# More unused products around the tile table, images 12 and 13 combined beside the last tiles, and two transfers on other queues

## The diff under test

TensorE does 90 unused products instead of 50 while VectorE makes the table, 56 instead of 30 behind the table's transposes, and 20 new ones ahead of the second tile's step. VectorE sums images 12 and 13 in the tail's fourth and fifth steps, and these images are transposed and added in three chunks in the fifth to seventh, like the groups before them; image 14 is summed in the seventh step too, into another buffer. ScalarE issues the store of images 10 and 11 (the sixth pair), at step 112, and SyncE issues the reads of the rest, which ScalarE issued after its loop.

```diff
--- before.py
+++ after.py
@@ -185,7 +185,7 @@
         one_sum = lambda flat: flat[:, 0:MAIN_ROWS].rearrange("p (t d) -> p t d", t=TPI)
         squares = sq_sq2[:, :, :].rearrange("p k n -> p (k n)")
         last_yin = [one_in(squares), one_in(idle)]
-        last_ysum = [ysum[:, 0, :, :], one_sum(idle[:, 2 * MAIN_ROWS:])]
+        last_ysum = [yin[:, 0, 0, :, :], one_sum(idle[:, 2 * MAIN_ROWS:])]
         last_ob = [squares[:, 0:MAIN_ROWS], idle[:, 3 * MAIN_ROWS:4 * MAIN_ROWS]]
         rest_at = 4 * MAIN_ROWS
         yre = idle[:, rest_at:rest_at + TOP * RTILES * P].rearrange("p (k t d) -> p k t d", k=TOP, t=RTILES)
@@ -213,7 +213,7 @@
         xTP = pair[0][:, 0, 0:2 * P].rearrange("p (h n) -> p h n", h=2)
         upP = [pair[1], pair[2]]
         groupP = pair[0][:, 1, :]
-        groupP7 = [pair[n][:, :, :].rearrange("p b n -> p (b n)")[:, 0:MAIN_ROWS] for n in (1, 2)]
+        lastP = pair[1][:, :, :].rearrange("p b n -> p (b n)")[:, 0:MAIN_ROWS]
         restP = pair[0][:, 0, 2 * P:4 * P]
         yP = [pair[3][:, k, 0:2 * P].rearrange("p (h n) -> p h n", h=2) for k in range(2)]
 
@@ -247,7 +247,6 @@
         y_in, ysum_done, yT_done, o_done, stored = [sem(s) for s in ("y_in", "ysum_done", "yT_done", "o_done", "stored")]
         rest_in, rsum_done, rT_done, rest_done, last_stored = [sem(s) for s in (
             "rest_in", "rsum_done", "rT_done", "rest_done", "last_stored")]
-        real_done = sem("real_done")
         last_in = sems("last_in", GROUP)
         early_pe, early_step, used_early, ones_set = [sem(s) for s in ("early_pe", "early_step", "used_early", "ones_set")]
 
@@ -420,15 +419,16 @@
             last = [sp.value_load(last_at[0:1, u:u + 1], min_val=32 * (TOP * TOKENS // PAIR // SLOTS),
                                   max_val=32 * (PAIRS // SLOTS + 1)) for u in range(SLOTS)]
             fetch(GROUPS - 2, False)
-            store(GROUPS - 3)
 
             for u in range(SLOTS):
                 sp.wait_ge(y_out[u], 32 * len(range(u, NEXT_TO_LAST, SLOTS)))
             fetch_rows(last_yin[0], (BATCH - 2) * MAIN_ROWS, 1, last_in[0])
             for u in range(SLOTS):
                 sp.wait_ge(y_out[u], last[u])
-            sp.sem_inc(real_done, 1)
             fetch_rows(last_yin[1], (BATCH - 1) * MAIN_ROWS, 1, last_in[1])
+            for k in range(TOP):
+                sp.dma_start(yre[:, k, :, :], result[k * TOKENS + MAIN:k * TOKENS + TOKENS, :]
+                             .rearrange("(t p) d -> p t d", p=P)).then_inc(rest_in, 16)
 
             store(GROUPS - 2)
             sp.wait_ge(rest_done, 1)
@@ -634,6 +634,10 @@
             act.wait_ge(w_in, 16 * 3)
 
             def pair_step(s, g, u, loop, expert, m):
+                if not loop and s == PAIRS - 1:
+                    act.wait_ge(o_done, 3 * (GROUPS - 2))
+                    act.dma_start(out.rearrange("b c h w -> c b (h w)")[:, BATCH - 6:BATCH - 4, 0:MAIN_ROWS], ob
+                                  ).then_inc(stored, 16)
                 if loop or s < PAIRS:
 
                     a.copy(wup_hi[:, u % 2, :], w01[:, bass.ds(expert[u], 1), :, :].rearrange("p o a m -> p (o a m)")
@@ -657,10 +661,6 @@
             over_pairs(act, pair_step, lambda g, loop: load_table(mybir.EngineType.Activation, 1, g, loop))
             pair_step(PAIRS + LAG, (PAIRS + LAG) // SLOTS, (PAIRS + LAG) % SLOTS, False, None, None)
 
-            act.wait_ge(real_done, 1)
-            for k in range(TOP):
-                act.dma_start(yre[:, k, :, :], result[k * TOKENS + MAIN:k * TOKENS + TOKENS, :]
-                              .rearrange("(t p) d -> p t d", p=P)).then_inc(rest_in, 16)
             act.wait_ge(rest_done, 2)
             act.dma_start(out.rearrange("b c h w -> c b (h w)")[:, :, MAIN_ROWS:],
                           obr.rearrange("p (b n) -> p b n", n=REST)).then_inc(last_stored, 16)
@@ -1017,13 +1017,19 @@
 
             def combine(m, u, loop):
 
-                if not loop and m == GROUPS - 2 and u < 3:
-                    add_chunk(m - 1, u, loop)
+                if not loop and m == GROUPS - 2:
+                    if u < 3:
+                        add_chunk(m - 1, u, loop)
+                    elif u < 5:
+                        sum_rows(m, u - 3, loop)
+                    if u == 6:
+                        dve.wait_ge(last_in[0], 16 * TOP)
+                        v.tensor_tensor(last_ysum[0], last_yin[0][:, 0, :, :], last_yin[0][:, 1, :, :], ALU.add
+                                        ).then_inc(rsum_done, 1)
+                    if u > 3:
+                        add_chunk(m, u - 4, loop)
                 elif (loop or 1 <= m < GROUPS - 2) and u in (0, 2, 4):
                     add_chunk(m - 1, u // 2, loop)
-                elif not loop and m == GROUPS - 2:
-                    if u >= 5:
-                        sum_rows(m, u - 5, loop)
                 elif u >= SLOTS - 2:
                     sum_rows(m, u - (SLOTS - 2), loop)
 
@@ -1049,17 +1055,10 @@
             over_pairs(dve, pair_step, lambda g, loop: load_table(mybir.EngineType.DVE, 1, g, loop))
 
 
-            dve.wait_ge(stored, 16 * (GROUPS - 2))
-            for i in range(GROUP):
-                dve.wait_ge(yT_done, 3 * (GROUPS - 2) + 1 + i)
-                v.tensor_tensor(ob[:, i, :], groupP7[i], xres[:, BATCH - 4 + i, 0:MAIN_ROWS], ALU.add
-                                ).then_inc(o_done, 1 + i)
-            dve.wait_ge(last_in[0], 16 * TOP)
-            v.tensor_tensor(last_ysum[0], last_yin[0][:, 0, :, :], last_yin[0][:, 1, :, :], ALU.add).then_inc(rsum_done, 1)
+            dve.wait_ge(rT_done, 1)
+            v.tensor_tensor(last_ob[0], lastP, xres[:, BATCH - 2, 0:MAIN_ROWS], ALU.add).then_inc(rest_done, 1)
             dve.wait_ge(rest_in, 16 * TOP)
             v.tensor_tensor(yrs, yre[:, 0, :, :], yre[:, 1, :, :], ALU.add).then_inc(rsum_done, 1)
-            dve.wait_ge(rT_done, 1)
-            v.tensor_tensor(last_ob[0], groupP7[0], xres[:, BATCH - 2, 0:MAIN_ROWS], ALU.add).then_inc(rest_done, 1)
             dve.wait_ge(last_in[1], 16 * TOP)
             for t in (0, TPI // 2):
                 part = slice(t, t + TPI // 2)
@@ -1076,10 +1075,10 @@
         @block.tensor
         def _(pe):
             t_ = nc.tensor
-            def keep_busy(n, at=3):
+            def keep_busy(n, at=3, bank=0):
 
                 for _ in range(n):
-                    t_.matmul(pair[at][:, 0, 0:P], ones_bf[:, :], ones_bf[:, :], start=True, stop=True)
+                    t_.matmul(pair[at][:, bank, 0:P], ones_bf[:, :], ones_bf[:, :], start=True, stop=True)
 
             pe.wait_ge(ones_set, 1)
             keep_busy(26)
@@ -1212,12 +1211,12 @@
             pe.wait_ge(used_early, 2)
             t_.matmul(pair[1][:, 0, 0:COUNTS * EXPERTS], ones_bf[:, :], useds[:, 1:BATCH + 2:GROUP, :], start=True, stop=True
                       ).then_inc(cnt_pe, 1)
-            keep_busy(50, 0)
+            keep_busy(90, 0)
             pe.wait_ge(cnt_dve, 1)
             for k in range(2):
                 ins = t_.matmul(pair[2][0:1, k, 0:P], tv[:, 4 + k:5 + k], ident[:, :], start=True, stop=True)
             ins.then_inc(tbl_pe, 1)
-            keep_busy(30, 0)
+            keep_busy(56, 0)
             pe.wait_ge(tbl_done, 1)
             pe.wait_ge(w_in, 16 * 3)
 
@@ -1231,12 +1230,17 @@
                 ins.then_inc(yT_done, 1)
 
             def combine(m, u, loop):
-                if not loop and m == GROUPS - 2 and u < 3:
-                    chunk(m - 1, u, loop)
+                if not loop and m == GROUPS - 2:
+                    if u < 3:
+                        chunk(m - 1, u, loop)
+                    elif u > 3:
+                        chunk(m, u - 4, loop)
                 elif (loop or 1 <= m < GROUPS - 2) and u in (0, 2, 4):
                     chunk(m - 1, u // 2, loop)
 
             def pair_step(s, g, u, loop, expert, m):
+                if not loop and s == 1:
+                    keep_busy(20, 0, 1)
                 if loop or 1 <= s <= PAIRS:
                     pe.wait_ge(xT_done, s)
                 if loop or s < PAIRS:
@@ -1269,18 +1273,11 @@
             def last_image(i, n, first, last):
                 pe.wait_ge(rsum_done, n)
                 for t in range(first, last):
-                    to = groupP7[0][:, t * P:(t + 1) * P] if i == 0 else pair[2][:, t // 3, t % 3 * P:(t % 3 + 1) * P]
+                    to = lastP[:, t * P:(t + 1) * P] if i == 0 else pair[2][:, t // 3, t % 3 * P:(t % 3 + 1) * P]
                     ins = t_.transpose(to, last_ysum[i][:, t, :], ident[:, :])
                 ins.then_inc(rT_done, 1)
 
-            for i in range(GROUP):
-                pe.wait_ge(ysum_done, 2 * (GROUPS - 2) + 1 + i)
-                for t in range(TPI):
-                    ins = t_.transpose(groupP7[i][:, t * P:(t + 1) * P], ysum[:, i, t, :], ident[:, :])
-                ins.then_inc(yT_done, 1)
-            pe.wait_ge(o_done, 3 * (GROUPS - 2) + 1)
             last_image(0, 1, 0, TPI)
```

(1 more changed line is left out.)

## The computation

```python
x = x + conv_ref(ln_c(x))       # depthwise 3x3, norm, relu, prune, pointwise, norm, relu, prune
t = to_tokens(x)                # 16 * 784 = 12544 tokens of 128
u = ln_t(t)
top_vals, top_idx = top_k(u @ wg, 2)
w = softmax(top_vals)
for e in range(16):             # hidden size 256
    h = silu(u @ w0[e]) * (u @ w1[e])
    t = t + dense_w[..., e:e+1] * (h @ wo[e])    # dense_w is w at top_idx, else 0
x = from_tokens(t)
```

## The kernel as it stood

| | before |
|---|---|
| median of 3 runs | 607.09 us (604.6 to 607.45) |
| the profiled execution | 605.04 us, span 603.3 us |
| TensorE busy | 551.5 us (91%) |
| VectorE busy | 483.1 us (80%) |
| GpSimd busy | 424.6 us (70%) |
| ScalarE busy | 379.6 us (63%) |
| chain of waits | TensorE 58%, VectorE 29%, issue 7%, ScalarE 3% |

### Profiler output for the unedited kernel

The page is one execution under the profiler, slowest core; times in us unless marked ns, Lnnn a source line. Parts: engine busy times, 40 slices in busy tenths (PEclk is TensorE's granted clock), DMA queues, the critical chain, the costliest instruction groups (busy, mean ns, idle before and its releaser), DMA issues.

```text
span 603.3 us, 14052 instructions
## 1 busy us (share of the span) xinstructions
PE 551.5 (91%) x4027; PEld 470.1 (78%) x4028; DVE 483.1 (80%) x1724; ACT 379.6 (63%) x1047; POOL 424.6 (70%) x443
## 2 busy tenths in 40 slices
PE   8899998888889998766899999999999999999994
PEld 6555555555555555555899999999999999999993
DVE  4599999999999999868577777778787878787785
ACT  3266555666665555441577777777777777777771
POOL 4007777777777777777777777777777777777675
PEclk9999999999999998987699999999999999999997
DMA  6799111111111111111953333363737464555567
GB/s 164 207 314 340 54 54 53 51 53 53 53 49 53 49 53 52 51 54 54 241 155 106 97 105 104 107 207 106 246 111 238 125 220 129 183 171 155 184 232 246
DMA packets 50934, 79.58 MB, mean 132 GB/s; under 512 B 13424, under 2 KB 34928, under 8 KB 50768
## 3 DMA queue, kind: packets, MB, share of 16 engines
q1 hardware_dynamic: 33920, 50.85, 27.9%
q0 software_dynamic: 13504, 27.88, 13.8%
q10 hardware_dynamic: 3472, 0.40, 0.4%
HBM read 40.69 MB, written 38.41 MB: 131 GB/s over the span
## 4 chain that ended last, share of the span: by engine, by line
PE 58%; DVE 29%; issue 7%; ACT 3%; DMA 1%; DVEq 1%; SPq 0%; ACTq 0%
PE pair L1252 27%; PE pair L1262 16%; DVE acc_x L740 9%; PE pair L1245 5%; PE pair L1138 4%; ACT h L555 3%; DVE mk L757 3%; PE pair L1129 3%; DVE idx L787 2%; DVE mk L747 2%; DVE top L783 1%; DVE xpad L724 1%; PE pair L1230 1%; DVE acc_x L764 1%; DVE hot L795 1%
## 5 line engine op out<-in xcount | busy, mean ns | idle before, releaser
L490 POOL DMA_INDIRECT sent<-rows,slot x192 | 190.2, 991 | 97.2 <-issue 54.6
L506 POOL DMA_INDIRECT result<-yb,acc_x x154 | 152.6, 991 | 51.1 <-issue 47.0
L1252 PE MATMUL pair<-xT_hi,wup_hi 128*128 128x256 f32 x452 | 137.9, 305 | 0.0
L1044 DVE TENSOR_TENSOR acc_x<-xpad,pair 128x512 f32<-128x512 f32 x113 | 77.6, 687 | 67.1 <-ACT xpad L655 67.0
L1252 PE MATMUL pair<-xT_lo,wup_hi 128*128 128x256 f32 x452 | 128.7, 285 | 0.0
L1252 PE MATMUL pair<-xT_hi,wup_lo 128*128 128x256 f32 x452 | 128.6, 285 | 0.0
L1129 PE MATMUL pair<-xpad,tap_diag 128*128 128x392 f32 x320 | 115.1, 507 | 14.0 <-DVE xpad L724 14.0
L1262 PE MATMUL pair<-wo_sb,acc_x 128*128 x904 | 119.0, 274 | 0.6 <-DVE acc_x L1044 0.6
L1262 PEld LDWEIGHTS pair<-wo_sb,acc_x 128*128 128x128 f32 x904 | 110.3, 191 | 0.8 <-issue 0.8
L1129 PEld LDWEIGHTS pair<-xpad,tap_diag 128*128 128x128 f32 x320 | 58.9, 191 | 60.4 <-DVE xpad L724 23.0
L1037 DVE TENSOR_TENSOR wup_lo<-w,wup_hi 128x128 fp32r<-128x128 f32 x452 | 102.6, 288 | 4.0 <-ACT wup_hi L639 3.7
(11 more groups left out here) (198 smaller groups left out, 818.6 us busy)
## 6 DMA issues: line engine op xcount, KB each, us to landing
rows<-result SPq DMA_DIRECT2D x14, 768.0 KB
acc_x<-sent SPq DMA_DIRECT2D x77, 130.0 KB, 2.2
xres<-in_x SPq DMA_DIRECT2D x16, 392.0 KB, 3.7
out_x<-h SPq DMA_DIRECT2D x7, 768.0 KB
padrow<-sent SPq DMA_DIRECT2D x36, 130.0 KB, 2.1
w<-in_L_ffn_w SPq DMA_DIRECT2D x2, 2048.0 KB, 13.7
sent<-rows,slot POOLq DMA_INDIRECT x192
result<-yb,acc_x POOLq DMA_INDIRECT x154
```

Of the source, the lines that this page charges most:

```text
L490: g.indirect_dma_start(out=sent, out_offset=bass.IndirectOffsetOnAxis(ap=to[:, t, c:c + 1], axis=0), in_=from_[:, t, c, :], in_offset=None ...
L506: g.indirect_dma_start(out=result, out_offset=bass.IndirectOffsetOnAxis(ap=xd[v][:, h, P + 1:P + 2].bitcast(I32), axis=0), in_=yb[v][:, h, ...
L1044: v.tensor_tensor(hh[:, (u - 1) % 2, :], sg[:, (u - 1) % 2, :], upP[(u - 1) % 2][:, 1, :], ALU.mult).then_inc(h_done, 1)
L1252: ins = t_.matmul(upP[k][:, c // 2, c % 2 * PAIR:(c % 2 + 1) * PAIR], wp[:, k, chunk], xp[:, k, :, :].rearrange("p h n -> p (h n)"), start ...
```

## Measured

Run time went up by 0.78%.

The changed kernel takes 612.6 us (median of 9 runs, 608.16 to 614.8) against 607.08 us before (9 runs, 604.6 to 607.45): a ratio of 1.0078, 95% interval 1.0061 to 1.0095. It is slower by 0.8%.

What follows compares the result with a forecast made beforehand. TensorE was taken to bound the tile loop, GpSimd's spare-tile writes to limit the end. Savings of 2.4 + 0.9 = 3.3 us, 3.8 with half a microsecond from less crowded transfers, gave 603.3 us, between 600.8 and 606.3.

Steps and rivals of the forecast that it cites:

- The end gains 0.9 us: Kernel's end: sums and adds of images 12 and 13 move into spare tiles' steps; last store earlier, end gains about 0.9 us.
- half a microsecond for less crowded transfers: Transfers, no place named: being less crowded they save half a microsecond, which takes the sum from 3.3 to 3.8 us.
- GpSimd's scatters of the spare tiles limit the end: After issuing the last store, SyncE still waits 1.4 us for GpSimd's writes of spare tiles, which the change doesn't shorten.
- The products keep the clock, which saves 2.4 us up to tile 7: Table and first tiles: more unused products hold TensorE's higher clock; 6.87 us would halve to 3.4, some 2.4 us saved.
- What is saved there moves the whole loop: Behind the first two tiles TensorE is nearly always busy, so the 2.4 us saved there move the whole tile loop.
- The way in which the prediction saw the time end on the other side: Table: clock falls all the same, products delay the tile loop some 3 us, kernel takes about 609 us; slower had 0.06.

## Afterwards

### Why the prediction was wrong

The main cause of the slowdown is one store. The change gives the store of images 10 and 11 to ScalarE, which issues it at step 112 of the tile loop, while SyncE no longer waits for it and reads 1.8 MB of results around it. In the changed kernel the store went out at 587.37 us and took 9.05 us to land, and VectorE, whose first add of images 12 and 13 overwrites the stored buffer, stood idle for 4.36 us, and TensorE's transposes and last multiplications with it. With that store alone put back on SyncE, ahead of the reads, the kernel took 605.9 us where the kernel before took 605.01 us (ratio 1.0011 instead of 1.0078); with the store left on ScalarE and only the add given another buffer it took 605.34 us (1.002).

**The end gains 0.9 us: wrong, and this step decided the sign.** The prediction counted the 1.82 us of adds that leave VectorE's closing chain, and took it that they run in the steps of the spare tiles. It didn't ask what those adds wait for at their new place, so the wait for the stored buffer stood at nothing in its sum. In the old place the wait for the store cost nothing, as the adds came after the loop; in the new place, two steps behind the one in which the buffer was filled, it is the wait that ends last. From tile 9 to the end the changed kernel takes 4.8 us more than before. The prediction also added half a microsecond for less crowded transfers, and no run shows it: the 1.5 MB of reads of images 14 and 15, which before went out behind the store, now went out ahead of it. The Trainium skill says in "DMA: Bandwidth & Descriptors", section "Issuing engines are not separate DMA queues", that transfers issued by the scalar, sync and gpsimd engines run on the same 16 DMA engines and interleave; the trace agrees: on another queue than the reads the 768 KB store took 9.05 us, and the DMA engines' busy share was 0.95 from 590 to 595 us.

**GpSimd's scatters of the spare tiles limit the end: right, and stronger than said.** The prediction had the last store go out 2 to 3 us earlier and SyncE still wait for these scatters. With the store put back on SyncE the last store goes out 2.6 us earlier in relation to the loop (284.2 us after tile 9's start, before 286.8), but SyncE then waits 3.5 us for the scatters where it waited 1.4 us before, the chain of waits ends with GpSimd's last scatter, and from tile 9 on hardly anything is gained (290.6 us against 290.8). The 0.9 us that the prediction took from SyncE's wait for its last store don't appear in the time.

**The products keep the clock, which saves 2.4 us up to tile 7: right.** From tile 0 to tile 7 TensorE took 18.64 us before and 16.27 us after. (In the changed kernel's trace the clock had already fallen ahead of the 90 products, so that they took 6.76 us and the table's transposes started 0.4 us after VectorE had the table; with the products alone they took 5.19 us, as forecast.) Where the clock falls without the new products differs: in the kernel before at the idle time ahead of the table's transposes, as the prediction has it, in two other traces with the old products only around the wait for the first tile (18.3 and 18.1 us up to tile 7). So which of the three sets of products holds the clock isn't shown.

**What is saved there moves the whole loop: wrong.** The prediction said that TensorE is nearly always busy behind the first tiles, and read from that that it would stay so if it came earlier. Tile 8's load came just in time: in the kernel before it was issued at 306.22 us, landed about 2.1 us later, and was needed at 309.99 us. It stands behind the table, eight loads, 16 padding writes (rows that fill the experts' regions up) and GpSimd's last send of token rows, none of which waits for a tile on TensorE in the program. With the products alone TensorE waited 3.17 us for it, the clock fell behind that wait, and the kernel took 606.52 us against 605.01 (ratio 1.0018). The slack isn't steady: the load went out 17.4 us after tile 0's start in the kernel before, but 20.3 us after it with the changes at the end alone, where TensorE waited 1.65 us for it with the old products, and 18.3 to 19.9 us after it in the four traces with the new products and the padding in its old place. In these four the padding writes took 10.4 to 11.8 us to go out, in the two with the old products 9.8 us; whether the products had a part in that stays open. With half of the padding writes ahead of the first loads the wait was gone and the trace was 1.4 us ahead of the same kernel with the old products, but the medians, 604.06 and 604.36 us with new and old products, show no gain in time.

The profiled span grew by 8.3 us, and the two stretches make it up: 1.04 us more up to tile 0, 2.37 us less up to tile 7, 3.29 us more up to tile 8 (3.13 us of it the wait) and 1.57 us more up to tile 9, at a lower clock, together 3.5 us; and 4.8 us from tile 9 on. The medians grew by 5.5 us only: the profiled execution of the kernel before was 2.0 us under its median, that of the changed kernel 0.9 us above. The changed kernel's runs lie from 608.16 to 614.8 us; that the landing of the sends and the padding writes spreads them is likely, as tile 8's load moved by up to 3.5 us between traces, and not shown.

The way in which the prediction saw the time end on the other side, that the clock falls all the same and the products then delay the tiles, was not it: in no trace with the new products did the first tiles run at the lower level.

### What to carry to other kernels

When work is moved earlier, list what it waits for at the new place, the release of its output buffer above all: a wait that cost nothing at the end can be the one that ends last in the middle, and an engine that works in order then holds up everything behind it. Before a store is handed to another queue, ask who reuses its source and which reads its old queue will now let loose beside it. And a stage that shows no idle time can have a load that arrives just in time: the slack of the next loads bounds what an earlier start can give, and one trace shows it for one execution only.

### What the runs showed of the hardware that was not expected

The idle time ahead of the table's transposes didn't always lower the clock. After 3.36 us of it in the kernel before, 30 products took 3.38 us; after 3.35 us with the changes at the end alone, and 3.51 us with the padding moved and the old products, 30 products took 1.85 us, and the clock fell only around the wait of 3.1 and 3.0 us for the first tile.

GpSimd's sends of token rows mostly took 0.97 us and followed each other at 1.27 us, but some took 1.37 to 1.51 us: 3 of 196 in the trace before, 11 in the one after, where the last send came at 303.70 us and not at 298.98. In each of the six other traces one or two took 1.39 us or more. That code is the same in all; the cause stays open.
